# Expert stages: up projection by units of 512 tokens, and V's bias added by TensorE

### What is the reference?

```python
x = x + 0.5 * ffn(layernorm(x), gate_w, w1, w2)
x = x + attn(layernorm(x), W_qkv, b_qkv)
x = x + 0.5 * ffn(layernorm(x), gate_w, w1, w2)
# attn
qkv = einsum('bsd,ed->bse', x, W_qkv) + b_qkv
q, k, v = split(qkv, 3)
y = softmax(where(causal, q @ k.T, -inf) / 16) @ v
# ffn, per expert e on its up to 1280 tokens
h = gelu(padded[e] @ w1[e])        # 256 -> 512
out_padded[e] = h @ w2[e]          # 512 -> 256
```

### What was edited?

In the expert phases the up projection, its Gelu and the splits work on units of 2, 2 and 1 groups an expert: a matmul of a full unit has 512 columns. The up projection's PSUM of four banks, two buffers of two banks before, is one buffer of four banks now. The transposes are two units ahead. The down projection is as before, group by group. The weights are split two parts at a time. In attention GpSimd's additions are gone, and V's product takes one more matmul for each 128 tokens: 128 rows of ones in which two meet the high and the low part of the bias, and zeros.

```diff
@@ -41,6 +41,12 @@
 GT = GRP * P
 PAIR = 2 * GPE
 NPAIR = E // 2
+QT = 2 * GT
+UNIT_GROUPS = (2, 2, 1)
+UNIT_PARTS = (4, 4, 2)
+UPE = len(UNIT_GROUPS)
+UNITS = 2 * UPE
+PARTS = 2 * sum(UNIT_PARTS)
 ROW = 288
 TOKEN = D + E
 EPS = 1e-5
@@ -757,6 +763,6 @@
-        xh = [sb(f"xh{i}", [P, DC, GT], F32R) for i in range(2)]
-        h = [sb(f"h{i}", [P, FC, GT], F32) for i in range(2)]
-        hh = [sb(f"hh{i}", [P, FC, GT], F32R) for i in range(2)]
+        xh = [sb(f"xh{i}", [P, DC, QT], F32R) for i in range(2)]
+        h = [sb(f"h{i}", [P, FC, QT], F32) for i in range(2)]
+        hh = [sb(f"hh{i}", [P, FC, QT], F32R) for i in range(2)]
@@ -788,16 +794,52 @@
         psum = s.psum
         px = [psum[:, i * BANK:(i + 1) * BANK] for i in (0, 1)]
-        ph = [psum[:, (2 + 2 * i) * BANK:(4 + 2 * i) * BANK] for i in (0, 1)]
+        ph = [psum[:, (2 + q) * BANK:(3 + q) * BANK] for q in range(4)]
         po = [psum[:, i * BANK:(i + 1) * BANK] for i in (6, 7)]
         end = NPAIR - 1
-        def ahead(i, j, n, part):
-
-            if j + n < PAIR:
+        def ahead(i, j, n, part, of=PAIR):
+
+            if j + n < of:
                 part(i, j + n)
             elif i is not end:
-                part(i + 1, j + n - PAIR)
+                part(i + 1, j + n - of)
+
+        def first_group(u):
+
+            return u // UPE * GPE + sum(UNIT_GROUPS[:u % UPE])
+
+        def first_part(u):
+
+            return u // UPE * sum(UNIT_PARTS) + sum(UNIT_PARTS[:u % UPE])
+
+        def groups_of(u):
+
+            return range(first_group(u), first_group(u) + UNIT_GROUPS[u % UPE])
+
...
+        def columns(j):
+
+            k = j - first_group(unit_of(j))
+            return slice(k * GT, (k + 1) * GT)
+
...
+        def bank_read(eng, i, u, q):
+
+            before = first_part(u - 1) + q if UNIT_PARTS[(u - 1) % UPE] > q else first_part(u - 2) + q
+            after(eng, act_h, i * PARTS + before + 1)
@@ -961,54 +1003,61 @@
                     where_taken(j, some, none)
-                def mm_up(i, j):
+                def mm_up(i, u):
+
+                    last_group = groups_of(u)[-1]
                     def some(tiles):
-                        p, w, n_rows = j % 2, j // GPE, tiles * P
-                        pe.wait_ge(x_lo, i * PAIR + j + 1)
-                        if j % GPE == 0:
+                        p, w = u % 2, u // UPE
+                        quad = UNIT_GROUPS[u % UPE] == 2
+                        n_rows = QT if quad else tiles * P
+                        pe.wait_ge(x_lo, i * PAIR + last_group + 1)
+                        if u % UPE == 0:
                             pe.wait_ge(w_split, (i * 2 + w) * 4 + 2)
                         for f in range(FC):
-                            if f % 2 == 0:
-                                after(pe, act_h, (i * PAIR + j - 2) * 2 + f // 2 + 1)
-                            out = ph[p][:, f * GT:f * GT + n_rows]
+                            q = f if quad else f // 2
+                            if quad or f % 2 == 0:
+                                bank_read(pe, i, u, q)
+                            at = 0 if quad else f % 2 * GT
+                            out = ph[q][:, at:at + n_rows]
                             n = 0
                             for a, b in ((w1h, xh), (w1h, xl), (w1l, xh)):
                                 for d in range(DC):
                                     last = pe.matmul(out, a[w][:, d, f * P:(f + 1) * P], b[p][:, d, 0:n_rows],
                                                      start=(n == 0), stop=(n == 3 * DC - 1))
                                     n += 1
-                            if f % 2:
+                            if quad or f % 2:
                                 last.then_inc(up, 1)
...
@@ -1018,14 +1067,19 @@
                     for w in range(2):
                         chosen_by[w] = pe.value_load(s.chosen_by[0:1, bass.ds(i * 2 + w, 1)], min_val=0,
                                                      max_val=T * TOPK)
-                    for j in range(PAIR):
-                        ahead(i, j, 2, turn)
-                        ahead(i, j, 1, mm_up)
-                        mm_down(i, j)
+                    for u in range(UNITS):
+                        ahead(i, u, 2, turn_unit, UNITS)
+                        ahead(i, u, 1, mm_up, UNITS)
+                        for j in groups_of(u):
+                            mm_down(i, j)
+
+                def turn_unit(i, u):
+                    for j in groups_of(u):
+                        turn(i, j)
                 chosen_by = [None, None]
-                turn(0, 0)
-                turn(0, 1)
+                turn_unit(0, 0)
+                turn_unit(0, 1)
                 mm_up(0, 0)
                 in_turn(pe, 0, end, body)
@@ -1033,18 +1087,20 @@
             def _(act):
                 def x_high(i, j):
                     act.wait_ge(turned, i * PAIR + j + 1)
-                    after(act, up, (i * PAIR + j - 1) * 2)
-                    act.activation(xh[j % 2][:], px[j % 2].rearrange("p (d t) -> p d t", d=DC),
+                    u = unit_of(j)
+                    after(act, up, i * PARTS + first_part(u - 1))
+                    act.activation(xh[u % 2][:, :, columns(j)], px[j % 2].rearrange("p (d t) -> p d t", d=DC),
                                    ACT.Copy).then_inc(x_hi, 1)
-                def gelu(i, j):
-                    p = j % 2
-                    for q in range(2):
-                        act.wait_ge(up, (i * PAIR + j) * 2 + q + 1)
-                        after(act, h_lo, (i * PAIR + j - 2) * 2 + q + 1)
-                        act.activation(h[p][:, 2 * q:2 * q + 2, :],
-                                       ph[p][:, q * BANK:(q + 1) * BANK].rearrange("p (f t) -> p f t", f=2),
-                                       ACT.Gelu).then_inc(act_h, 1)
+                def x_high_unit(i, u):
+                    for j in groups_of(u):
+                        x_high(i, j)
+
+                def gelu(i, u):
+                    after(act, h_lo, i * PARTS + first_part(u - 1))
+                    for q in range(UNIT_PARTS[u % UPE]):
+                        act.wait_ge(up, i * PARTS + first_part(u) + q + 1)
+                        act.activation(part_of(h, u, q), part_of_bank(u, q), ACT.Gelu).then_inc(act_h, 1)
                 def weight(i, j):
@@ -1104,19 +1164,19 @@
                                           ALU.subtract).then_inc(w_split, 1)
                 def body(i):
-                    for j in range(PAIR):
-                        ahead(i, j, 2, x_low)
-                        ahead(i, j, 1, split_h)
-                        part = j % GPE - 1
-                        if part >= 0 and j < GPE:
-                            split_w(i, 1, part)
-                        elif part >= 0 and i is not end:
-                            split_w(i + 1, 0, part)
+                    for u in range(UNITS):
+                        ahead(i, u, 2, x_low_unit, UNITS)
+                        ahead(i, u, 1, split_h, UNITS)
+                        for part in ((0, 1), (2, 3), ())[u % UPE]:
+                            if u < UPE:
+                                split_w(i, 1, part)
+                            elif i is not end:
+                                split_w(i + 1, 0, part)
@@ -1289,14 +1352,6 @@
                     pool.wait_ge(meanvar, b + 1)
                     norm_factors(pool, s, mv, vareps, rstd, shift, scaled, b)
-                def bias(b, h):
-
-                    pool.wait_ge(xr_in[h], b * 16 + 16)
-                    rows = slice(h * HALF, (h + 1) * HALF)
-                    pool.tensor_tensor(xr[:, rows, :], xr[:, rows, :],
-                                       bv[:].unsqueeze(1).to_broadcast([P, HALF, D]),
-                                       ALU.add).then_inc(xr_biased[h], 1)
-
@@ -1311,14 +1366,12 @@
                 def body(b):
                     if routed(b):
                         r.pool_scale(pool, b - 1)
-                    bias(b, 1)
                     if b < end:
                         gather_y(b + 1, 1)
                     if b > 1:
                         r.pool_send(pool, b - 2, 0)
                     if b < end:
                         scale(b + 1)
-                        bias(b + 1, 0)
                     if b < end - 1:
@@ -1395,7 +1446,8 @@
                             t = slice((2 * u + k) * P, (2 * u + k + 1) * P)
                             last = split_product(v_bank[u % 2][:, k * D:(k + 1) * D],
                                                  [(xTh[:, d, t], xTl[:, d, t]) for d in range(DC)],
-                                                 [(wh[:, d, 2 * D:3 * D], wl[:, d, 2 * D:3 * D]) for d in range(DC)])
+                                                 [(wh[:, d, 2 * D:3 * D], wl[:, d, 2 * D:3 * D]) for d in range(DC)],
+                                                 extra=(v_bank[u % 2][:, k * D:(k + 1) * D], ones_rows[:], bv_rows[:]))
```

(110 more changed lines are left out.)

### Where does the old version spend its time?

One profiled execution on the slowest core, in us unless ns is written; L12 is line 12 of the kernel. 1 busy time (PEld: TensorE's weight loads), 2 busy tenths in 40 slices (PEclk: granted clock), 3 DMA queues, 4 the chain that ended last, 5 costly groups with the idle time before them and its releaser, 6 DMA issues. The chain is left out here.

```text
span 1663.8 us, 32392 instructions
## 1 busy us (share of the span) xinstructions
PE 1457.5 (88%) x10972; PEld 1376.6 (83%) x10973; DVE 1090.4 (66%) x2829; ACT 690.5 (42%) x1348; POOL 836.3 (50%) x809
## 2 busy tenths in 40 slices
PE   4887799999999972899988989998189999999995
PEld 4664799999999972788877888887089999999995
DVE  4998566666667644768777767765165666677663
ACT  3431334444344332454544544463044444454442
POOL 1534743434344306343766657654635556666665
PEclk9955899999999995999999999998589999999998
DMA  4440556556666436243434435422266766777753
GB/s 144 155 141 26 163 185 215 174 182 202 184 186 200 147 124 194 80 129 107 143 124 151 131 112 164 137 73 83 96 171 144 134 141 126 156 158 133 161 87 45
DMA packets 186175, 233.33 MB, mean 140 GB/s; under 512 B 15328, under 2 KB 164320, under 8 KB 186080
## 3 DMA queue, kind: packets, MB, share of 16 engines
q1 hardware_dynamic: 143072, 154.44, 29.4%
q0 software_dynamic: 43008, 77.63, 21.4%
HBM read 121.00 MB, written 111.02 MB: 139 GB/s over the span
## 5 line engine op out<-in xcount | busy, mean ns | idle before, releaser
L878 POOL DMA_INDIRECT out<-m_yo,m_xg x160 | 262.6, 1641 | 194.3 <-ACT m_yo L1060 109.3
L1005 PE MATMUL psum<-m_w2h,m_hh 128*128 128x256 f32 x1092 | 311.2, 285 | 0.0
L1005 PE MATMUL psum<-m_w2l,m_hh 128*128 128x256 f32 x1092 | 309.2, 283 | 0.0
L1005 PE MATMUL psum<-m_w2h,m_hl 128*128 128x256 f32 x1092 | 309.1, 283 | 0.0
L868 POOL DMA_INDIRECT m_xg<-rows,m_gidx x160 | 166.3, 1040 | 224.7 <-ACT m_yo L1055 192.6
L1045 ACT ACTIVATE m_h<-psum 128x512 f32<-128x512 f32 x320 | 189.1, 600 | 192.8 <-PE psum L978 190.7
L1078 DVE TENSOR_TENSOR m_xl<-psum,m_xh 128x512 fp32r<-128x512 f32 x160 | 110.4, 690 | 198.3 <-ACT m_xh L1037 197.9
L978 PE MATMUL psum<-m_xh,m_w1h 128*128 128x256 f32 (+1 forms) x1112 | 236.3, 294 | 0.6 <-DVE m_xl L1078 0.6
L1090 DVE TENSOR_TENSOR m_hl<-m_h,m_hh 128x512 fp32r<-128x512 f32 x320 | 222.8, 696 | 11.0
L978 PE MATMUL psum<-m_xl,m_w1h 128*128 128x256 f32 (+1 forms) x1112 | 225.1, 284 | 0.0
L978 PE MATMUL psum<-m_xh,m_w1l 128*128 128x256 f32 (+1 forms) x1112 | 224.9, 284 | 0.0
(11 more groups left out here) (210 smaller groups left out, 3019.1 us busy)
## 6 DMA issues: line engine op xcount, KB each, us to landing
rows<-m_empty SPq DMA_DIRECT2D x16, 1440.0 KB, 6.3
m_xg<-rows SPq DMA_DIRECT2D x80, 288.0 KB, 3.4
y<-m_yo SPq DMA_DIRECT2D x80, 256.0 KB, 2.3
raw<-w SPq DMA_DIRECT2D x32, 512.0 KB, 5.0
m_raw<-w SPq DMA_DIRECT2D x32, 512.0 KB, 5.2
r_xc<-x SPq DMA_DIRECT2D x16, 512.0 KB, 4.2
rows<-r_xn SPq DMA_DIRECT2D x8, 1024.0 KB, 7.4
at_xa<-x SPq DMA_DIRECT2D x16, 512.0 KB, 5.0
```

The source lines that it names most:

```text
L878: pool.indirect_dma_start(stream[:, :], bass.IndirectOffsetOnAxis(xg[j % NXG][:, t, TOKEN:TOKEN + 1].bitcast(U32), axis=0), yo[b][:, t, :] ...
L1005: last = pe.matmul(out, a[p][:, f, t * P:(t + 1) * P], b[w][:, f, :], start=(n == 0), stop=(n == 3 * FC - 1))
```

### How long did it take before?

| what | value |
|---|---|
| time, median of 3 (range) | 1662.36 us (1660.89 to 1668.02) |
| the profiled execution: time, span | 1665.55 us, 1663.8 us |
| granted TensorE clock, mean of the span | 0.928 |
| TensorE matmuls busy | 1457.5 us (88%), 10972 matmuls |
| VectorE, ScalarE, GpSimd busy | 1090.4, 690.5, 836.3 us |
| TensorE busy in 1300 to 1650 us (m2) | 344.16 of 350 us, clock 1.00 |
| TensorE busy in 330 to 560 us (m1) | 226.57 of 230 us, clock 1.00 |
| TensorE busy in 760 to 860 us (attention) | 93.79 of 100 us, clock 1.00 |
| line 1296, GpSimd, V's bias | 16 of 2397 ns (median); no engine is seen waiting for it |

### What was expected?

The prediction took TensorE to bound both expert phases and to be over 90% busy where V's bias is added. Its terms, -20 - 3 + 9 + 7.7 - 1.5, gave about -8 us: 1655 us, range 1644 to 1668.

### Did it help?

Change in run time: -1.5%.

| | before | after |
|---|---|---|
| time, median (range) | 1662.82 us (1660.89 to 1668.02) | 1638.78 us (1637.9 to 1639.06) |
| ratio | | 0.9852 (95%: 0.9832 to 0.9872) |
| span of the profiled execution | 1663.8 us | 1637.3 us |

The page of the kernel after: span, busy time of the engines, the clock in 40 slices, and two groups of rows.

The account below looks back on a forecast made before the run.

Parts of the forecast that it names:

- The additions were waited for by nobody, so they give back only 1.5 us: Attention: 16 additions of 2.4 us leave GpSimd; no one waited for them, so only 1.5 us is given back.
- The bias adds 64 matmuls, 7.7 us: Attention, V's product: 64 more matmuls of 256 columns cost 7.7 us, as TensorE is over 90% busy there.
- Matmuls of 512 columns instead of twice 256 save 0.31 us a unit of two groups, 20 us: Up projection, both expert phases: 24 matmuls a unit save 0.013 us each, 0.31 us; 64 units save 20 us.
- Fewer switches between kinds of matmul, 3 us: Expert phases: turning two groups in one go drops a few switches between kinds of matmul, saving an estimated 3 us.
- Two more groups to transpose before the first up projection cost 9 us in both phases: Start of each expert phase: four groups are turned before the first up projection, costing 4.5 us a phase, 9 us.
- No new waits inside the expert phases: Expert phases: no new waits, as each unit has a whole down projection between its up projection and its use.

### Why was the prediction wrong?

It forecast 1655 us, 1644 to 1668; the kernel takes 1638.8 us. The main cause of the gap: taking the additions of V's bias off GpSimd shortened the path of attention, by more than the matmuls in their place lengthened it. The forecast had this edit cost 6.2 us (7.7 us of matmuls less 1.5 us given back). With the expert stages left as before, it took the kernel from 1662.4 to 1652.4 us, 10.0 us off. The 6.2 and the 10.0 us together are the gap of 16.2 us. In the kernel after, one of the two additions a batch put back at its old place in GpSimd's queue brings back 15.7 us.

- *The additions were waited for by nobody, so they give back only 1.5 us: this step failed.* They gave back some 14 us, by estimate from the 10.0 us that the bias edit took off and the 3.9 us that its matmuls cost. No engine's wait named the addition, and that was true. But behind it in GpSimd's order stood 8 gathers and 8 sends, each starting 0.2 to 0.3 us after the end of the one before. VectorE waited 5.25 us for the last send before it could overwrite the table of slots that the sends read; the low parts of Q and K stood behind that in VectorE's program; TensorE waited 2.8 us for them, up to 4.0 us in a batch and 13.0 us in all. After the change it is 2.0 us, and with one addition a batch put back at its old place 10.9 us. The trace before had each of these waits, one link at a time.
- *It left out the clock.* Behind such waits a 256-column matmul went from 0.28 to 0.41 us. In attention before, the granted clock was 0.72 in the mean of 6 us behind four waits and 0.70 in that of 10 us behind a fifth; by estimate (6 x 0.28 four times, 10 x 0.30) that cost 10 us. After, attention shows 1.00. Three of the five waits were for the low parts of Q and K; the other two, of 2.9 and 2.8 us, were for the low parts of the probabilities, and what caused them stays open. They were absent from these batches when only the expert stages were changed, so part of the 13.1 us between the two traces of attention may be theirs. The fall of the clock came back behind each of four waits of 2.2 to 2.5 us with the addition put back. With only the expert stages changed it followed two of four such waits, so a wait of this length can bring it and need not. The Trainium skill, "TensorE: Matmul & The Clock Gate", section "What's actually happening", describes a gate that lets half of the pulses through by default and opens with activity; the traces agree on the half level, with 0.50 from 979 to 985 us of the trace before, behind the wait of 4.0 us.
- *The bias adds 64 matmuls, 7.7 us: mis-sized.* With them left out again the kernel took 1634.1 us instead of 1637.9 us, so they cost 3.9 us. The first two batches of attention even got 0.7 and 1.0 us shorter with them, where TensorE has waits that they seem to fill; that wasn't shown for certain.
- *Matmuls of 512 columns instead of twice 256 save 0.31 us a unit of two groups, 20 us: right.* In the trace after, 48 matmuls of 256 columns take 5.76 us and 24 of 512 take 5.47 us: 0.29 us a unit and 18.6 us in 64.
- *Fewer switches between kinds of matmul, 3 us: wrong in its mechanism.* Eight transposes in one go take 0.87 us, twice the 0.43 us of four. But TensorE's gaps once a pass of the loop, in which it waits for nothing that the profile shows, fell from 7.6 us in 6 of them to 2.4 us in 5, which no term had. The loop holds fewer instructions; that this is why was not tested.
- *Two more groups to transpose before the first up projection cost 9 us in both phases: the right mechanism.* The first up projection comes 6.6 and 5.3 us later. 1.7 us of this are the transposes of four groups that are done sooner and not added, so some 10 us are lost.
- *No new waits inside the expert phases: right.* TensorE has no wait for ScalarE or VectorE between the first and the last down projection of either phase, before or after. The two phases gave 14.3 us, and the terms for them summed up to 14 us; that it met so closely is in part luck, as the 5.2 us of shorter gaps stood in no term and took the place of the 3 us for switches, while two other terms were each some 1 us off. With attention left as before, the expert edit took 13.0 us off.

### What carries over to other kernels?

Before an instruction is called free because nobody waits for it, follow what stands behind it in its engine's queue, to the last instruction there that another engine waits for, and from that on to the bounding engine; ask too who must overwrite what the queue still reads. Work on an engine's queue costs by its place: 2.4 us a batch behind which GpSimd still had 3.9 us of idle time cost some 2 us in the whole kernel, and the same 2.4 us at the head of 16 transfers with no wait between them cost 15.7 us. And a short wait of TensorE in each pass of a loop can cost most of its own length once more through the clock: 1.7 us by estimate behind each wait of 2.2 to 2.5 us with the addition put back.

### What did the runs show of the hardware?

The granted clock that a profile shows can be wrong for a whole phase. The window of 120 to 140 us, in the routing phase (start:end, length, TensorE busy, granted clock, DMA), kernel before:

```profile
120.00:140.00 20.00, 18.77 (x87) 0.50 0.36 125
```

The kernel after:

```profile
120.00:140.00 20.00, 18.76 (x88) 1.00 0.37 127
```

The code there is the same, busy time agrees to 0.01 us and the phase ends at 175.0 and 175.2 us, yet one shows the half clock and the other the full one. At 175 us four transposes take 1.11 and 1.12 us in the two, against 0.60 us later in the phase at full clock, so both ran at the low clock there and the 1.00 is wrong. So the span's mean clock, 0.928 and 0.963, is no measure of this change; the durations of single matmuls are. The Trainium skill, "TensorE: Matmul & The Clock Gate", section "Seeing it yourself", warns that these clock events have been observed to be unreliable; the 1.00 of this window agrees with that.
